# Sort, edge tables and source rows as one list-scheduled phase, in a four-part GNN kernel

## What was changed

- `sort_edges`, `edge_tables` and `isolated_rows` go; a phase `prelude` does the work of all three in one list-scheduled order.
- The source nodes' chunks are the first 25 jobs of the stream (123 jobs with the 98 of all rows, 130 ticks: 32, 21, 15, 6 and 56). Their rows are gathered by GpSimd, and taps store intermediate rows to the tables; the copies for the taps are made by ScalarE. In this phase the inverse root of all four norms of a tick is one GpSimd `pow` of 128x16, in place of a ScalarE square root and a VectorE reciprocal.
- The histogram of the sort also gives each node's table row; the 100 scatters to `node_row` go, and the source's row travels with the edge in `pairs` (three words instead of two). The rank inside a tile is added by a matmul instead of a VectorE reduction.
- The stream's stage B takes x from a third buffer of stage A instead of loading it again.
- The first layer gathers its rows from table 0 (98 gathers) instead of loading them in order, and `store0` goes.
- In the hop phase scaling and adding become one VectorE `scalar_tensor_tensor` per tile that reads PSUM, in place of four ScalarE activations and one VectorE addition per chunk.

```diff
--- before.py
+++ after.py
...
-def isolated_rows(nc, a, w, name, chunks, passes, taps=None, slots=None):
...
-def sort_edges(nc, a, w, c, pairs):
...
-                    mine("same", u)
-                    done(dve.tensor_tensor_reduce(out=same[u][:], in0=same[u][:], in1=c["below"][:], scale=1.0,
-                                                  scalar=1.0, op0=ALU.mult, op1=ALU.add, accum_out=rank[u][:]))
...
-def edge_tables(nc, a, w, c, pairs, g, flat, mean_out, inv_out):
...
-            for t in range(NT):
-                pool.indirect_dma_start(node_row, bass.IndirectOffsetOnAxis(g["last"][:, t:t + 1], 0),
-                                        c["slot1"][:, t:t + 1], None, bounds_check=NODE_ROWS - 1,
-                                        oob_is_err=False).then_inc(scattered, 16)
-            pool.wait_ge(scattered, 16 * NT)
-            for t in range(NT):
-                pool.indirect_dma_start(found[:, t:t + 1], None, node_row,
-                                        bass.IndirectOffsetOnAxis(g["src"][:, t:t + 1], 0),
-                                        bounds_check=N - 1, oob_is_err=False).then_inc(fetched, 16)
...
+AX = 3
+SOURCES = NCH
+TAPS = {"w0": "A", "w1": "A", "w2": "A", "w3": "B", "w4": "C", "w5": "C", "w6": "C", "w7": "D", "w8": "E", "w9": "E"}
...
+    def source(self, stage, k):
+
+        return k - LAG[stage] < SOURCES
...
+            if s.source("A", k):
+                for t in range(TPC):
+                    add(f"A_g{t}", k, "pool", 1.3, ("A_xn", k - AX), ("B_x", k - AX + 1), seen=2.5)
+            else:
+                add("A_load", k, "sp", 0.06, ("A_xn", k - AX), ("B_x", k - AX + 1), seen=3.5)
...
+        if s.with_sources:
+            add("L_rs", k, "pool", 3.0, ("L_ve", k), *((st + "_xn", p) for st in "ACDE"))
+        else:
+            add("L_sq", k, "act", 2.8, ("L_ve", k))
+            add("L_rs", k, "dve", 0.16, ("L_sq", k), *((st + "_xn", p) for st in "ACDE"))
...
+            if s.source("A", k):
+                add("A_w0", k, "sp", 0.06, ("A_xn", k), seen=2.6)
+                add("A_p1", k, "pe", 0.5, ("A_h0", k), ("B_k3", k), ("A_k2", p))
+                add("A_k1", k, "act", 0.6, ("A_p1", k), ("A_w1", p))
+                add("A_w1", k, "sp", 0.06, ("A_k1", k), seen=2.6)
...
+def stream_gpsimd(pool, s, index, bound):
+
+
+    def fetch(k, t):
+        if t == 0:
+            s.wait(pool, "A_xn", k - AX)
+            s.wait(pool, "B_x", k - AX + 1)
+        n = k * TPC + t
+        pool.indirect_dma_start(s.b["A_x"][k % AX][:, t * D:(t + 1) * D], None, s.a["x"],
+                                bass.IndirectOffsetOnAxis(index[:, n:n + 1], 0),
+                                bounds_check=bound, oob_is_err=False).then_inc(s.g_in[k % AX], 16)
+
+    def root(k):
+        s.wait(pool, "L_ve", k)
+        for st in "ACDE":
+            s.wait(pool, st + "_xn", k - 1)
+        s.steps.mark("L_rs", pool.tensor_tensor(s.b["L_rs"][:], s.b["L_ve"][:], s.w["power"][:, 0:4 * TPC], ALU.pow))
+
+    return {**{f"A_g{t}": (lambda k, t=t: fetch(k, t)) for t in range(TPC)}, "L_rs": root}
...
-        s.steps.mark("B_x", dve.tensor_tensor(b["B_out"][k % 2][:], s.ps["B"][:], b["B_x"][:], ALU.add))
+        s.steps.mark("B_x", dve.tensor_tensor(b["B_out"][k % 2][:], s.ps["B"][:], b["A_x"][(k - 1) % AX][:],
+                                                    ALU.add))
...
+def prelude_graph(stream, length):
+
+
+    g = Graph()
+    for t in range(SORTED):
+        g.add("ht", t, "dve", 0.45, 0.0, [("hc", t - HR4)])
+        g.add("hc", t, "pe", 0.2, 0.0, [("ht", t)])
+    g.add("cnt", 0, "dve", 0.6, 0.0, [("hc", SORTED - 1)])
+    g.add("tot", 0, "pe", 1.6, 0.0, [("cnt", 0)])
...
+    g.add("nr", 0, "dve", 5.0, 0.0, [("beg", 0)])
+    g.add("nt", 0, "pe", 0.5, 0.0, [("nr", 0)])
+    g.add("nc", 0, "dve", 0.8, 0.0, [("nt", 0)])
+    g.add("ns", 0, "sp", 0.2, 0.0, [("nc", 0)], 2.6)
+    first, pace = 45.0, (SORT_END - 45.0) / (2 * SORTED)
+    for t in range(SORTED):
+        c = t // TPC
+        due = first + t * 2 * pace
+        g.add("gf", t, "pool", 1.3, first + t * pace, [("ns", 0)], 2.5)
+        g.add("wc", t, "act", 0.6, due, [("wu", t - 1), ("set", 0), ("wl", t - HT)])
+        g.add("wh", t, "dve", 0.85, due, [("hc", SORTED - 1), ("wl", t - HR4), ("wu", t - HR4), ("wr", t - HR4)])
+        g.add("wl", t, "pe", 0.95, due, [("wh", t), ("wc", t), ("wr", t - 2), ("nc", 0)])
+        g.add("wu", t, "pe", 0.2, due, [("wc", t), ("wh", t)])
+        g.add("wr", t, "dve", 0.55, due, [("wl", t)])
+        if t == tiles_of(c)[-1]:
+            g.add("wt", c, "dve", 0.1, due, [("wr", t)])
+            g.add("pr", c, "dve", 0.25, due, [("gf", t)])
+            for k in tiles_of(c):
+                g.add("sc", k, "pool", 1.3, first + (SORTED + k) * pace, [("wt", c), ("pr", c)], 2.5)
+    due = SORT_END
+    g.add("near", 0, "sp", 0.2, due, [("sc", SORTED - 1)], 3.0)
+    g.add("d", 0, "dve", 1.0, due, [("near", 0)])
+    g.add("fs", 0, "sp", 0.06, due, [("d", 0)], 2.6)
...
+    g.add("sq", 0, "act", 2.8, due, [("cl", 0)])
+    g.add("pw", 0, "dve", 1.3, due, [("sq", 0)])
+    g.add("fw", 0, "dve", 13.0, length, [("bl", 0)])
+    for c in range(NCH):
+        due = SORT_END + 20.0 + c * (length - SORT_END - 20.0) / NCH
+        g.add("mm", c, "dve", 1.2, due, [("cl", 0), ("bl", 0), ("ms", c - 2)])
+        g.add("ms", c, "sp", 0.06, due, [("mm", c)], 2.6)
+        g.add("ct", c, "dve", 0.6, due, [("bl", 0)])
+    stream_graph(g, stream, even_due(length, stream.ticks, -20.0))
+    return g
...
+            def node_rows(_):
+
+                wait(dve, "beg", 0)
+                linked(dve.tensor_tensor(upto, start, count, ALU.add))
...
+                steps.mark("nr", dve.tensor_tensor(upto, upto, total, ALU.mult))
...
+            def walk(t):
...
+                e = slice(t * P, (t + 1) * P)
+                dve.tensor_scalar(lo_t[t % HR4][:], lo_b[:, e], c["part"][:], None, ALU.is_equal)
+                dve.scalar_tensor_tensor(out=same[t % HR4][:], in0=lo_b[:, e], scalar=cols[:, 1, t:t + 1], in1=c["above"][:],
+                                         op0=ALU.is_equal, op1=ALU.mult)
+                steps.mark("wh", hot_rows(t))
+
+            def rank(t):
+                wait(dve, "wl", t)
+                wait(dve, "wr", t - 2)
+                steps.mark("wr", dve.tensor_tensor_reduce(out=looked[t % 2], in0=ps[t % 2][:, 0:HI], in1=hot_hi[t % HR4][:],
+                                                          scale=1.0, scalar=1.0, op0=ALU.mult, op1=ALU.add,
+                                                          accum_out=base[:, t:t + 1]))
...
+            def own_rows(q):
+
+                ts = slice(tiles_of(q)[0], tiles_of(q)[-1] + 1)
+                dve.wait_ge(fetched[q], 16 * len(tiles_of(q)))
+                linked(dve.scalar_tensor_tensor(out=tmp[:, ts], in0=found[:, ts], scalar=0.0, in1=own[:, ts],
+                                                op0=ALU.is_equal, op1=ALU.mult))
+                steps.mark("pr", dve.scalar_tensor_tensor(out=pair[:, ts, 1], in0=tmp[:, ts], scalar=-1.0, in1=found[:, ts],
+                                                          op0=ALU.add, op1=ALU.add))
...
-        g.add("sxn", c, "act", 1.65, due, [("snm", c), ("t0", c - SN), ("store0", c - SN)])
-        g.add("store0", c, "sp", 0.06, due, [("sxn", c)], 2.6)
+        g.add("sxn", c, "act", 1.65, due, [("snm", c), ("t0", c - SN)])
...
-        if l == 0:
-            g.add("vl", q, "sp", 0.06, due - 15, [("agg", q - LV)], 3.0)
-            there = ("vl", q)
-        else:
-            made = [("store", (l - 1) * NCH + j) for j in range(NCH)] if c == 0 else []
-            for t in tiles_in(c):
-                g.add(f"gv{t}", q, "pool", 1.3, due - 10, [("agg", q - LV), *made], 2.5)
-            there = (f"gv{tiles_in(c)[-1]}", q)
+        made = [("store", (l - 1) * NCH + j) for j in range(NCH)] if c == 0 and l else []
+        for t in tiles_in(c):
+            g.add(f"gv{t}", q, "pool", 1.3, due - 10, [("agg", q - LV), *made], 2.5)
+        there = (f"gv{tiles_in(c)[-1]}", q)
...
-        g.add("tv", q, "pe", 0.5, due, [(f"gv{tiles_in(c)[-1]}", q), ("sm", q - 4)])
+        g.add("tv", q, "pe", 0.5, due, [(f"gv{tiles_in(c)[-1]}", q), ("row", q - 4)])
         g.add("run", q, "dve", 1.27, due, [("tv", q), ("run", q - 1), ("tx", q - HA)])
         g.add("tx", q, "pe", 0.5, due, [("run", q)])
-        g.add("sm", q, "act", 1.65, due, [("tx", q), ("store", q - HR), ("o", q - HR)])
-        g.add("row", q, "dve", 0.69, due, [("sm", q)])
+        g.add("row", q, "dve", 1.15, due, [("tx", q), ("store", q - HR), ("o", q - HR)])
...
-            def scaled(q):
...
-                for t in range(TPC):
-                    e, k = slice(t * D, (t + 1) * D), c * TPC + t
-                    ins = act.activation(rows[q % HR][:, e], bank(q)[:, e], ACT.Identity, scale=g["mix"][:, k:k + 1])
-                steps.mark("sm", ins)
-
```

(127 more changed lines are left out.)

1245 lines of the change are left out of this document (482 added, 763 removed).

## The program it belongs to

```python
# x (50000, 128), src and dst (12500,) edges sorted by dst
edge_index = jnp.stack([src, dst])
deg = jnp.maximum(segment_sum(ones, dst, 50000), 1.0)
h = relu(layernorm(x)); x = x + L0(h, edge_index)   # 4 layers: elu(mean_agg(X[src]) @ Wrel[l] + b[l] + X @ Wroot[l])
h = relu(layernorm(x)); x = x + L1(h, edge_index)   # 3 GCN convolutions of width 32, sigmoid, then a 32x128 product
h = relu(layernorm(x)); x = x + L2(h, edge_index)   # edge MLP 256-256-128, mean to the node, node MLP
h = relu(layernorm(x)); x = x + L3(h, deg ** -0.5)  # 10 steps: h = 0.9 * norm * agg((h * norm)[src]) + 0.1 * h0
```

## Baseline

| | before |
|---|---|
| median of 3 runs | 4856.5 us (4855.0 to 4859.6) |
| the profiled execution | 4858.3 us, its span 4856.5 us |
| busy: PE, PEld | 3204.0 us (66%), 1875.4 us (39%) |
| busy: DVE, ACT, POOL | 3210.1 us (66%), 2646.9 us (55%), 2587.9 us (53%) |
| mean granted clock of TensorE | 0.811 of full speed |

### One profiled run, no edit

The page is one execution under the profiler, slowest core; times in us unless marked ns, Lnnn a source line. Parts: engine busy times, 40 slices in busy tenths (PEclk is TensorE's granted clock), DMA queues, the critical chain, the costliest instruction groups (busy, mean ns, idle before and its releaser), DMA issues. The chain is left out here.

```text
span 4856.5 us, 58028 instructions
## 1 busy us (share of the span) xinstructions
PE 3204.0 (66%) x14040; PEld 1875.4 (39%) x14040; DVE 3210.1 (66%) x11234; ACT 2646.9 (55%) x5675; POOL 2587.9 (53%) x2478
## 2 busy tenths in 40 slices
PE   5663003555664899997788599996777777777740
PEld 1121001333332555565445344444444444444420
DVE  6663403667675777787888854547778777777760
ACT  0221001222335887866668566657888877888830
POOL 0334774332216446685677232307666777776776
PEclk9555556778876999998789799998889888898865
DMA  3001101222224654453224233314333433433331
GB/s 124 0 0 59 55 1 55 93 87 82 86 95 161 199 158 155 153 170 93 66 63 143 75 119 95 100 60 126 120 120 120 123 123 122 121 122 120 109 93 40
DMA packets 295365, 486.13 MB, mean 100 GB/s; under 512 B 71794, under 2 KB 108771, under 8 KB 294558
## 3 DMA queue, kind: packets, MB, share of 16 engines
q1 hardware_dynamic: 222686, 369.66, 22.2%
q0 software_dynamic: 72384, 113.22, 9.3%
HBM read 257.89 MB, written 226.00 MB: 100 GB/s over the span
## 5 line engine op out<-in xcount | busy, mean ns | idle before, releaser
L2434 POOL DMA_INDIRECT hop_V<-hop_table,g_row x980 | 1023.2, 1044 | 421.6 <-issue 307.7
L326 PE MATMUL src_ps<-w_ident,src_xn 128*128 128x128 f32 x300 | 71.6, 399 | 564.0 <-DVE src_xn L475 563.9
L2495 DVE TENSOR_TENSOR_SCAN hop_agg<-g_follows,hop_agg,hop_ps 128x512 f32<-128x512 uint8 x250 | 319.4, 1278 | 175.7 <-PE hop_ps L2457 174.5
L1664 POOL DMA_INDIRECT layer_V<-table,g_row x294 | 300.8, 1023 | 233.8 <-DMA table<-layer_em 147.2
L413 ACT ACTIVATE src_hT<-src_ps 128x512 f32<-128x512 f32 x75 | 44.8, 598 | 677.0 <-PE src_ps L326 676.4
L1968 POOL DMA_INDIRECT gcn_V<-table,g_row x294 | 304.5, 1036 | 127.6 <-issue 86.0
L2483 ACT ACTIVATE hop_rows<-hop_ps,g_mix 128x128 f32<-128x128 f32 x1000 | 283.9, 369 | 152.4 <-PE hop_ps L2457 151.5
L308 POOL TENSOR_TENSOR src_rs<-src_ve,w_power 128x4 f32<-128x4 f32 x100 | 102.9, 1063 | 471.2 <-DVE src_ve L470 471.2
L2457 PE MATMUL hop_ps<-w_ident,hop_V 128*128 128x128 f32 x1000 | 185.6, 316 | 207.5 <-DMA hop_V<-hop_table,g_row 206.5
L326 PEld LDWEIGHTS src_ps<-w_ident,src_xn 128*128 128x128 f32 x300 | 48.9, 201 | 586.9 <-DVE src_xn L475 586.9
L677 POOL DMA_INDIRECT pairs<-sort_pair,sort_to x100 | 105.0, 1050 | 294.8 <-DVE sort_to L794 272.0
(11 more groups left out here) (527 smaller groups left out, 10146.6 us busy)
## 6 DMA issues: line engine op xcount, KB each, us to landing
hop_table<-hop_rows SPq DMA_DIRECT2D x225, 256.0 KB
table<-src_tap SPq DMA_DIRECT2D x125, 256.0 KB
layer_mean<-mean SPq DMA_DIRECT2D x100, 256.0 KB, 3.0
all_A_x<-in_x SPq DMA_DIRECT2D x98, 256.0 KB
all_B_x<-in_x SPq DMA_DIRECT2D x98, 256.0 KB
out<-all_E_o SPq DMA_DIRECT2D x98, 256.0 KB, 2.1
hop_table<-src_tap SPq DMA_DIRECT2D x75, 256.0 KB, 3.4
table<-layer_em SPq DMA_DIRECT2D x75, 256.0 KB, 2.7
```

What stands on the lines that cost most here:

```text
L326: ins = pe.transpose(ps[u][:, c], xn[u][:, c], w["ident"][:])
L1664: pool.indirect_dma_start(V[q % LV][:, t * D:(t + 1) * D], None, T[l], bass.IndirectOffsetOnAxis(g["row"][:, k:k + 1], 0), bounds_check=sl ...
L2434: pool.indirect_dma_start(V[q % HV][:, t * D:(t + 1) * D], None, table(p), bass.IndirectOffsetOnAxis(g["row"][:, k:k + 1], 0), bounds_chec ...
L2495: steps.mark("run", dve.tensor_tensor_scan(agg[q % HA][:], follows[:, span_of(q % NCH)], bank(q)[:], before, ALU.mult, ALU.add))
```

## A guess before measuring

The merged first phase was taken to be bound by its busiest engine, VectorE, at 80% busy. From 4856 us: minus 680 (first phase), minus 30 (layer, gcn, edge), plus 10 (hop), about 4155 us, range 4050 to 4290 us.

## On the chip

The edit saved 14.4% of the run time.

| | before | after |
|---|---|---|
| median | 4855.8 us (4 runs, 4853.1 to 4859.6) | 4155.5 us (4 runs, 4147.4 to 4162.7) |
| ratio | | 0.8561, interval 0.8551 to 0.8571 |
| span of the profiled execution | 4856.5 us | 4160.4 us |
| busy: DVE, PE | 3210.1, 3204.0 us | 3054.2, 3117.0 us |
| mean granted clock | 0.811 | 0.878 |

What follows compares the result with a forecast made beforehand.

Steps and rivals of the forecast that it cites:

- the serial waits inside the old phases: First three old phases: sort walks in order, tables wait for GpSimd's DMAs one by one, source rows take five non-overlapping passes; unpriced.
- no engine bounded the old phases: First three old phases, ending at 1445 us: VectorE busy for only 259, 72 and 472 of 416, 329 and 673 us.
- VectorE at 80% sets the length of the new phase: Merged first phase: VectorE busy 80%, so about 730 us, from 30 to near 765 us, 680 us earlier than before.
- inverse roots, bounded at 136 us ahead: First phase, GpSimd: one power of 16 columns per tick, 32 costing at most 136 us; GpSimd stays below VectorE.
- The size of VectorE's work: First phase: source ticks 290 us at about 10.6 us each, sort about 225, tables 72; 590 us in all.
- The layer phase: Seven ticks fewer across layer, gcn and edge, credited 30 us together; 98 more gathers beside the layer phase, given no charge.
- The gcn and edge phases: With layer, seven ticks fewer, about 75 us of VectorE's work, of which 30 us credited to all three.
- The hop phase: VectorE's longer addition, about 120 us over 250 chunks, would make it busy for 86% of the phase; charged 10 us slower.
- The other side: First phase: fixed order makes 32 ticks wait, about 45 us each; prelude over 1440 us, time about 4880 us; slower 0.02.

## Afterwards

### Why the prediction was right, and which of its terms were not

The kernel went from 4855.8 to 4155.5 us, and 4155 us was forecast. The total fits more closely than its parts do: the closeness is luck, as two errors of about 45 us cancel.

**The main cause: sort, tables and source rows take 781 us instead of 1463 us.** Three things make it up, told apart by a kernel that keeps every part of the change but puts the source rows behind the tables (only their first 8 gathers run beside the tables); it took 4412.2 us, in one run. Sort and tables alone then take 422 us, where they took 745 us before: 323 us. The largest piece is the tables, 79 us now and 329 us before. GpSimd in the old table phase:

```profile
L858 POOL DMA_INDIRECT node_row<-c_slot,g_last x100 | 110.0, 1100 | 30.4 <-issue 30.4
L863 POOL DMA_INDIRECT idx_found<-node_row,g_src x100 | 99.9, 999 | 32.1 <-issue 30.1 <-DMA node_row<-c_slot,g_last 1.9
L852 POOL TENSOR_TENSOR g_norm<-idx_cols,idx_half 128x100 f32<-128x100 f32 x1 | 16.4, 16422 | 16.5 <-DVE idx_cols L935 16.5
L854 POOL TENSOR_TENSOR g_dinv<-idx_deg,idx_half 128x100 f32<-128x100 f32 x1 | 16.3, 16347 | 0.0
```

Its 200 indirect DMAs, first 100 scatters and then 100 gathers, took 272 us with the gaps before them, and two powers of 128x100 another 33 us, while VectorE, whose busy time in the 329 us was 72 us, had little to do. The changed kernel has no scatters to the node table, its 98 gathers run during the sort, and a ScalarE square root (0.4 us) and VectorE reciprocals (0.8 us each) stand in place of the powers. The sort takes 343 us instead of 416 us; what shortened it was not divided further. The source rows in overlapping ticks take 608 us instead of 718 us in five passes: 110 us. The rest, 250 us, comes from running the two side by side. The forecast named the serial waits inside the old phases but put no price on them: it took the new length from VectorE's work alone, as the effect of running everything side by side. That part is a little over a third of the gain.

**That no engine bounded the old phases was right.** VectorE, the busiest, was busy for 824 of 1463 us.

**That VectorE at 80% sets the length of the new phase gave nearly the right size, for a reason that holds by half.** It is busy for 629 of 781 us, 80.5%. But 80% is no ceiling: with two unused additions per tile of the sort (101 us of work, 85 us more of busy time) it rose to 86%, the phase grew by 46 us and the kernel by 53 us. With the f32 product of each tile made twice on TensorE (85 us of work, 55 us more of busy time) phase and kernel grew by 34 us. With the inverse root of each tick made twice on GpSimd (92 us more of busy time, in the chain of every tick) the phase grew by 10 us and the kernel by 21 us. So VectorE and TensorE (608 of 781 us) both hold the phase, an added us costs about half of itself on either, and GpSimd costs the least. Its inverse roots, bounded at 136 us ahead, took 95 us (2.97 us for 16 columns).

**The size of VectorE's work was too small.** The forecast put the source ticks at 290 us, from the hop phase's cost per tick; with nothing beside them they keep VectorE busy for 355 us. Part of this is the division: 592 us of the old hop phase's VectorE time were divided by 56 ticks, but these hold 49 to 56 jobs of each stage, 261 in all or 52.2 full ticks, so a full tick costs 11.3 and not 10.6 us. With 144 stage jobs, 28.8 full ticks, that gives 327 us. It put all of the phase at 590 us; it is 629 us. The new phase therefore ends 43 us later than forecast (808, not 765 us). The old phases also end 45 us later than the forecast took them to (1490, not 1445 us: the trace shows their last stores until 1487 us). The two errors cancel by luck, and 680 us forecast met 683 us measured.

**The layer phase was mis-sized.** Three ticks fewer should have helped, and the 98 gathers beside them were charged nothing. It became 28 us longer. With plain loads in order instead of those gathers it is 771 us again and the kernel takes 4129.3 us, 26 us less. The gathers stand in the first of the four layers, which took 105 us before (1650 to 1755 us), with TensorE busy for 101 us and GpSimd for 2.5 us. GpSimd needs about 1.3 us for each gather, 130 us for the 98, and this part now takes 142 us (968 to 1110 us). The gcn and edge phases, with two ticks fewer each, are 28 us shorter together; the forecast credited 30 us to all three.

**The hop phase had the wrong sign.** Ten us were charged for VectorE's longer work, which rose from 1108 to 1195 us, 84% of the stretch. The stretch became shorter, 1421 instead of 1433 us. With scaling and addition put back on ScalarE and VectorE it is 1442 instead of 1421 us and the kernel takes 4178.3 us, 23 us more. GpSimd's gathers set the pace here (980 of them, busy for 997 us, and 322 us of issue gaps), and each is shorter after the change: 1018 ns against 1041 ns with the scaling put back and 1044 ns before, 22 to 25 us over the phase. What lengthens them is VectorE's addition of two SBUF tiles and not ScalarE's work, as the last part shows. The remaining 9 us between before and the kernel with the scaling put back are left open.

So what lies behind the first phase, forecast at -20 us together, measured -13 us, made of +28 (layer), -28 (gcn and edge) and -13 (hop).

**The other side** was not near. It asked that the ticks do not overlap, at about 45 us each, a figure that none of its rows gives. They take 608/32 = 19 us each alone, and the last of them ends 781 us after the start beside the sort.

### What to carry to other kernels

When serial phases are merged, first ask how much of each is waiting that no neighbour causes: here 433 of 683 us came from shorter parts and only 250 us from running them together. The average busy share of another phase, 77% there and 80% assumed, came near the 80.5% of the new list-scheduled phase, but it is not a bound (86% with added work); adding known work to one engine at a time shows which engine holds the phase, and by how much. An idle engine is no free room by itself: 98 gathers put on a GpSimd that was busy for 2.5 of 105 us need 130 us in a row, became longer than what they ran beside, and cost 26 us, where the rows could have been loaded in order.

### What was not expected of the hardware

**The sort's matmuls were shorter, at a higher clock, beside the stream's.** The f32 product of 128x128 by 128x391 of the sort, each recorded as two instructions, from the groups of the kernel before, of the kernel with the source rows last, and of the changed kernel's first phase (mean ns of one behind the comma):

```profile
L707 PE MATMUL sort_ps_l<-sort_table,sort_lo_t 128*128 128x391 f32 x200 | 167.2, 940 | 118.3 <-DVE sort_hot_hi L730 73.7 <-ACT sort_table L716 44.6
```

```profile
L1095 PE MATMUL sort_ps<-YT,sort_lo_t 128*128 128x391 f32 x196 | 143.0, 827 | 61.2 <-issue 43.7 <-ACT YT L1136 12.0 <-DVE sort_base L1208 2.6
```

```profile
L1094 PE MATMUL sort_ps<-YT,sort_lo_t 128*128 128x391 f32 x196 | 87.3, 529 | 5.7 <-issue 3.6 <-DVE sort_hot_hi L1155 1.7
```

One instruction takes 940, 827 and 529 ns. The granted clock of the first phase is 0.66 before, 0.65 in the sort and tables alone, and 0.92 in the changed kernel, that is mostly the upper of its two levels (2.4 GHz, the lower is 1.2 GHz). In the stretch from 130 to 332 us alone it is 0.50 before (TensorE busy for 126 of 202 us) and 0.97 after (163 of 202 us). For the same matmuls (x2756 and x2755) TensorE is busy for 732 us in the kernel with the source rows last, sort and tables and ticks together, and for 608 us in the changed one. How much of the 250 us of running side by side is owed to this was not measured. These are clocks of one profiled execution each, and the kernel before ran at means of 0.81 and of 0.88 to 0.89 in other executions without a difference in its time. The Trainium skill, "TensorE: Matmul & The Clock Gate", section "What's actually happening", says that a gate passes the array's clock at half or full rate by how busy the array has been; the trace agrees, as the same product takes nearly half the time once other matmuls fill its gaps.

**Indirect gathers get longer when VectorE adds two SBUF tiles beside them.** In the hop phase they take 1044 ns before, 1041 ns with the scaling and the addition put back, and 1018 ns in the changed kernel, mean of 980. The traces tell VectorE's addition from ScalarE's work, by the starts and ends of their records. In the kernel with both put back, the 332 gathers that overlap in time with a VectorE instruction `TENSOR_TENSOR` with both inputs in SBUF take 1092 ns and the 647 others 1014 ns; the 361 that overlap with ScalarE's scaling take 1035 ns and the 618 others 1044 ns. And where only VectorE additions of two SBUF tiles were put into the sort, with ScalarE's work unchanged, GpSimd's three groups of indirect DMAs in the first phase became longer, first in the changed kernel, then with the additions:

```profile
L519 POOL DMA_INDIRECT all_A_x<-in_x,sort_src_c x100 | 106.2, 1062 | 94.8 <-DVE all_B_out L753 52.7 <-issue 29.3 <-DVE sort_src_c L1337 12.2
L1047 POOL DMA_INDIRECT sort_found<-sort_node_row,sort_src_c x98 | 101.5, 1035 | 28.4 <-issue 27.7 <-ACT all_E_o L642 0.3 <-ACT all_C_xn L642 0.3
L1056 POOL DMA_INDIRECT pairs<-sort_pair,sort_to x98 | 98.7, 1007 | 49.4 <-issue 25.7 <-DVE sort_to L1214 22.9 <-DVE all_B_out L753 0.6
```

```profile
L519 POOL DMA_INDIRECT all_A_x<-in_x,sort_src_c x100 | 110.0, 1100 | 101.5 <-DVE all_B_out L753 61.7 <-issue 26.6 <-DVE sort_src_c L1340 12.3
L1048 POOL DMA_INDIRECT sort_found<-sort_node_row,sort_src_c x98 | 108.6, 1108 | 29.1 <-issue 27.8 <-ACT all_E_o L642 0.6 <-DVE all_B_out L753 0.3
L1057 POOL DMA_INDIRECT pairs<-sort_pair,sort_to x98 | 106.7, 1089 | 57.1 <-DVE sort_to L1217 29.8 <-issue 26.1 <-ACT all_D_xn L642 0.6
```

The same three in the kernel whose sort makes its f32 product twice on TensorE instead are at 1060, 1028 and 1016 ns. The Trainium skill, "SBUF — State Buffer", section "SBUF: two separate sides", says that VectorE and GpSimd share a pair of ports under an exclusive lock and that a VectorE instruction with both inputs in SBUF contends with a GpSimd one that reads SBUF; these gathers and scatters, whose row numbers lie in SBUF, agree in that they contend, though the median of the 332 gathers beside such an addition is still 999 ns and the longest takes 1716 ns.

**One instruction holds the others up at the end of the new phase.** The rows of VectorE and TensorE near the end of the first phase, after:

```profile
786.79 13.48 DVE L1311 TENSOR_TENSOR g_follows<-YT 128x12799 uint8<-128x12799 f32 x1
...
804.11 0.71 PEld L542 LDWEIGHTS pre_all_psB<-w_ident,all_B_h 128*128 128x128 f32 x4 [11.76 <-DVE all_B_h L741]
```

`g_follows` over 12799 columns takes 13.5 us, and TensorE waits 11.8 us for VectorE behind it. Whether cutting it up would save that was not tried.
